# Band scores on 128 rows, band queries partly on GpSimd, gated tiles prepared two ahead, and the gated shared expert two blocks behind the routing

## The chip, the cores and the metric

The program runs on one core of one Trainium2 chip. The metric is the device time of one execution in microseconds (us); the time before is 2612.29 us, the median of three runs (2607.69 to 2615.93). The engines of the core are named as in the profile: PE is TensorE, DVE is VectorE, ACT is ScalarE, POOL is GpSimd, SP is SyncE (here it only issues DMAs). Each engine works through its own instructions in order, and waits on semaphores that the others raise.

## The reference

Six layers stand one after the other on a tensor of 4 x 1024 x 128. Layers 1 and 3 are the same gated mixture of experts, layers 4 and 6 another mixture (with SiLU), layer 2 an attention with a memory, layer 5 an attention over a band. The change touches layers 1, 3 and 5, cut here to what matters:

```python
# gated mixture (layers 1 and 3); xt is the layer-normalised x
idx = top_k(softmax(xt @ gate_w.T) + gate_b, 2)            # routing: 2 of 8 experts
h1, h3 = xt @ w1[e].T + b1[e], xt @ w3[e].T + b3[e]        # up, per expert
g, l = min(h[..., ::2], 7), clip(h[..., 1::2], -7, 7)      # h = h1 * h3
y = (g * sigmoid(1.702 * g) * (l + 1)) @ w2[e].T + b2[e]
out = sum of the two routed experts by weight + shared expert (same form, every token)

# band attention (layer 5), 8 heads of 16, a band of 32 positions to each side
Q, K = x_qk @ Wq.T + bq, x_qk @ Wk.T + bk
qn, kn = Q / norm(Q), K / norm(K)                          # per head
dist = sqrt(clip(2 * (1 - qn . kn), 0, 4))
attn = softmax(-0.5 * dist / 0.5) within the band
joint = softmax(Q) . softmax(K) over all pairs of positions # its entropy sets a gate
out = attn @ V, a curvature term of it, then @ Wo.T
```

## The kernel before

A token block is 512 tokens (`BLOCK`), so there are 8 trips (`TRIPS`). Each engine's list is written out by hand in the order in which it stands in the code; no scheduler moves it.

**Gated stage** (`gated_stage`, run twice; tensors `g_...`, `kg_...`). Phase one routes every block and computes the shared expert. For each block PE turns the tokens (L583) and makes the logits (L598), DVE finds the top two (`dve_top2`), counts them, and from the positions that PE adds up (`pe_positions`, L338 and L340) makes each token's slot (`dve_slots`, L347 to L351). POOL then scatters the block's rows to memory in expert order with 8 indirect DMAs (L360). The shared expert of a block is `above` on PE (12 products of 512 columns, L732 to L734), `third` and `sigmoid` on ACT, `products` (L934), `activate` (L939 to L945) and `add_shared` (L950) on DVE, `below` on PE (L740, L744). In trip j every engine works at the shared expert of block j and at the routing of blocks j+1 to j+3. Products run in a split precision: x and the weights are kept as a high part and a low part (`x_hi`, `x_lo`; up[..., 0] and up[..., 1]).

When all rows are scattered, the slots are read back as 39 tiles of 256 rows (`MAX_TILES`), each of one expert. Per tile: PE turns the rows (L457), ACT makes the high part (`tile_high`, L887), DVE the low part (`tile_low`, L1019) and copies the tile's expert's weights, both parts, 1024 columns (`tile_weights`, L1012); PE multiplies (L776 to L778); ACT adds the bias (L906); DVE multiplies (L1030), clips (L1034, L1040) and joins (L1044); ACT's sigmoid-like function is L912; PE projects down (L788, L792); ACT scales (L894), and POOL scatters the result with two indirect DMAs (L446). Rows, parts and weights are prepared one tile ahead.

**Band stage** (`band_attention_stage`). `band_queries` makes Q and K (tensors `bq_...`): in each of 8 trips DVE chooses the input (L2359, L2362), adds the bias (L2369), takes maxima and shifts (L2373, L2375), sums squares (L2379) and exponentials (L2385), and scales to softmax (L2391) and to unit length (L2401). It is DVE's list that runs without a gap. `band_entropies` (`be_...`) is the joint entropy. `band_windows` (`bw_...`) makes the band attention in 32 units, four to a trip: PE makes a unit's scores (L2629) as 16 products of 32 rows (two heads) and 64 columns, against a key tensor kept twice with every second head at zero; DVE clips them (L2754), ACT takes root and exponential (L2709, L2713), DVE masks (L2761), PE multiplies with the values (L2650) and runs a tail of four small steps (L2659, L2664, L2669, L2675). Scores run two trips ahead. SP loads the values at the start of the stage with 64 DMAs (L2607).

## Time and profile before

| what | value |
|---|---|
| median of the runs | 2612.29 us |
| the profiled execution, its own time | 2620.41 us |
| its span in the trace | 2618.6 us |
| PE busy | 2025.5 us, 77% |
| DVE busy | 1881.7 us, 72% |
| ACT busy | 1361.5 us, 52% |
| POOL busy | 1060.1 us, 40% |
| both gated stages | 32 to 311 us, 1060 to 1345 us |
| band queries | 1701 to 1795 us |
| band entropies | 1795 to 2117 us |
| band windows | 2117 to 2303 us |

The stages follow one another with a barrier between them, so a stage's own time is what a change in it can move; busy shares over the whole span mix stages with different limits. In the rows below, "remote" and "another core or an unknown queue" name a wait whose end the trace does not show; there is only one core here. "issue" is time in which the engine waited for nothing that the trace shows. PEclk is TensorE's granted clock: 1.0 is 2.4 GHz, 0.5 is 1.2 GHz.

### The profile page before, as it was taken

Reading aid. Unit: us, or ns where it says so; the run is one execution under the profiler, and the core shown is the slowest. Engines: PE = TensorE matmul, PEld = TensorE weight load, DVE = VectorE, ACT = ScalarE, POOL = GpSimd, SP = SyncE. Lnnn points to the kernel's source line nnn. Section 1 sums busy time; section 2 is a strip of 40 time slices with the busy share of each in tenths; the row PEclk is TensorE's granted clock in tenths of the full one; section 3 lists DMA queues with packets and bytes.
Section 4 is the critical chain, followed back from the end, with each engine's and each line's share of the span. In section 5 each row is a group of like instructions: output and inputs, shape, how many; then the busy total and the mean of one; then the engine's idle time right before and its main releaser. Section 6 shows DMA issues by size and latency. Waiting matters only on the chain. (4 is left out here: it accounts for less than half of the span.)

```text
span 2618.6 us, 85308 instructions
## 1 busy us (share of the span) xinstructions
PE 2025.5 (77%) x34490; PEld 1671.3 (64%) x34490; DVE 1881.7 (72%) x4442; ACT 1361.5 (52%) x2226; POOL 1060.1 (40%) x977
## 2 busy tenths in 40 slices
PE   3777579999999998567738898564666689859895
PEld 3566468888888887556626798453222268637895
DVE  4777579999999998677764443696999965454443
ACT  1545334444444444344526454256999955635452
POOL 3655544444444444464545466303100000035463
PEclk7779789999999999688969899676555555669997
DMA  5122400000000000012251222201333220031224
GB/s 123 38 84 76 134 3 1 0 0 0 0 0 0 0 0 2 22 58 77 72 154 42 73 78 65 66 0 32 61 52 63 49 63 9 3 90 41 87 78 120
DMA packets 112880, 125.48 MB, mean 48 GB/s; under 512 B 24248, under 2 KB 94504, under 8 KB 112064
## 3 DMA queue, kind: packets, MB, share of 16 engines
q1 hardware_dynamic: 91760, 84.85, 13.4%
q0 software_dynamic: 18176, 37.79, 4.3%
q8 instruction: 104, 1.70, 0.3%
q10 hardware_dynamic: 2768, 0.55, 0.2%
q14 instruction: 72, 0.59, 0.1%
HBM read 60.00 MB, written 46.20 MB: 41 GB/s over the span
## 5 line engine op out<-in xcount | busy, mean ns | idle before, releaser
L2548 DVE CUSTOM_DVE_ANT_0 be_logs<-be_joint,be_logs 128x1024 f32<-128x1024 f32 x256 | 293.3, 1220 | 10.2 <-ACT be_logs L2531 9.2
L2531 ACT ACTIVATE be_logs<-be_joint,b_tiny 128x1024 f32<-128x1024 f32 x256 | 283.8, 1114 | 19.6 <-PE be_joint L2516 11.9
L2516 PE MATMUL be_joint<-be_parts_k,be_parts_q 64*128 64x512 f32 x512 | 202.2, 789 | 109.6 <-DVE be_sums L2548 91.4
L446 POOL DMA_INDIRECT d_pairs<-s_y_tile,s_x_tiles x156 | 178.4, 1143 | 129.0 <-DVE s_y_tile L1404 101.8
L2516 PEld LDWEIGHTS be_joint<-be_parts_k,be_parts_q 64*128 64x128 f32 x512 | 73.7, 285 | 238.0 <-DVE be_sums L2548 216.5
L1764 POOL TENSOR_TENSOR m_roped_q<-m_raw_q,kg_xn 128x512 f32<-128x512 f32 x64 | 82.5, 1289 | 328.9 <-ACT m_raw_q L1686 328.9
L446 POOL DMA_INDIRECT d_pairs<-g_y_tile,g_x_tiles x156 | 160.7, 1030 | 134.6 <-ACT g_y_tile L894 97.2
L1404 DVE TENSOR_SCALAR s_y_tile<-s_ps_y,s_x_tiles 128x128 f32<-128x128 f32 x156 | 47.5, 346 | 148.6 <-PE s_ps_y L1238 82.2
L1238 PE MATMUL s_ps_y<-s_down,s_a_tile 128*128 x1248 | 151.7, 275 | 0.0
L1238 PEld LDWEIGHTS s_ps_y<-s_down,s_a_tile 128*128 128x128 f32 x1248 | 145.9, 192 | 0.0
L1515 PE MATMUL m_front<-m_xnT,m_w_rot 128*128 128x128 f32 x1024 | 143.4, 284 | 3.2 <-DVE m_turned_q L1820 3.2
L1314 ACT ACTIVATE s_a_tile<-s_ps_h,s_tile_bias 128x256 f32<-128x256 f32 x312 | 122.4, 475 | 34.5 <-PE s_ps_h L1221 34.4
L1515 PE MATMUL m_front<-m_xnT,kg_xn 128*128 128x128 f32 x1024 | 139.0, 284 | 0.6 <-ACT m_xnT L1671 0.6
L1515 PEld LDWEIGHTS m_front<-m_xnT,m_w_rot 128*128 128x128 f32 x1024 | 126.0, 194 | 7.6 <-DVE m_turned_q L1820 3.4
L1515 PEld LDWEIGHTS m_front<-m_xnT,kg_xn 128*128 128x128 f32 x1024 | 124.2, 195 | 6.8 <-DVE m_w_rot L1955 0.9
L2614 POOL MEMSET bw_padded<- 128x512 f32 x1 | 0.5, 524 | 277.4 <-POOLq L63 277.4
L776 PE MATMUL g_ps_h<-g_x_hi,g_up_tile 128*128 128x256 f32 x312 | 98.7, 316 | 15.8 <-DVE g_up_tile L1012 14.7
L1724 ACT COPY m_oT<-m_back 128x1024 f32<-128x1024 f32 x32 | 32.5, 1017 | 129.7 <-PE m_back L1614 129.7
L1219 PE MATMUL s_ps_h<-s_x_hi,s_up_tile 128*128 128x256 f32 x312 | 95.7, 307 | 3.7 <-DVE s_x_lo L1396 3.7
L1030 DVE SCALAR_TENSOR_TENSOR g_prod_tile<-g_ps_h,g_tile_bias,g_t_tile 128x256 f32<-128x256 f32 x156 | 68.0, 477 | 37.8 <-ACT g_t_tile L906 16.3
L1686 ACT COPY m_raw_q<-m_front 128x512 f32<-128x512 f32 x64 | 37.5, 585 | 109.3 <-PE m_front L1515 109.3
L2629 PE MATMUL bw_sim<-b_qnT,b_knT 32*128 32x64 f32 x1024 | 92.5, 404 | 1.6 <-PEq L63 1.6
(503 smaller groups left out, 6215.2 us busy)
## 6 DMA issues: line engine op xcount, KB each, us to landing
g_x_tiles<-d_rows SPq DMA_DIRECT2D x78, 132.0 KB
s_x_tiles<-d_rows SPq DMA_DIRECT2D x78, 132.0 KB
bw_v<-b_v SPq DMA_DIRECT2D x64, 68.0 KB, 2.1
d_rows<-d_rows SPq DMA_DIRECT2D x32, 132.0 KB
s_down<-L_ffn_We SPq DMA_DIRECT2D x16, 256.0 KB, 4.9
be_parts_q<-be_high_q SPq DMA_DIRECT2D x64, 64.0 KB, 2.3
be_parts_q<-b_soft_q SPq DMA_DIRECT2D x64, 64.0 KB, 2.3
be_parts_k<-be_high_k SPq DMA_DIRECT2D x60, 64.0 KB, 2.3
```

Of the source, the lines that this page charges most:

```text
L446: nc.gpsimd.indirect_dma_start(out=pairs[:, :], out_offset=bass.IndirectOffsetOnAxis(ap=x_tile[i % LOADS_AHEAD][:, h, D:D + 1].bitcast(U32 ...
L776: nc.tensor.matmul(h, up_tile[b][:, 0, m, part, :], x_hi[b][:, 0:SLOT_ROWS], start=(k % 2 == 0), stop=False, skip_group_check=True)
L1030: nc.vector.scalar_tensor_tensor(out=prod_tile[b][:, part, :], in0=ps_h[2 * b + 1][:, part * SLOT_ROWS:(part + 1) * SLOT_ROWS], scalar=til ...
L1219: nc.tensor.matmul(h, up_tile[b][:, 0, chunk], x_hi[b][:, 0:SLOT_ROWS], start=(k % 2 == 0), stop=False, skip_group_check=True)
L1238: last = nc.tensor.matmul(y, a_tile[b][:, k, h * P:(h + 1) * P], down[:, bass.ds(experts[i], 1), k * D:(k + 1) * D], start=False, stop=(k ...
L1314: nc.scalar.activation(a_tile[b][:, k, :], ps_h[2 * b + k // 2][:, (k % 2) * SLOT_ROWS:(k % 2 + 1) * SLOT_ROWS], ACT.Silu, bias=tile_bias[ ...
L1515: last = nc.tensor.matmul(front_ps[bank][:, k * P:(k + 1) * P], weights[:, column + k * P:column + (k + 1) * P], xnT[:, :], start=(k == 0) ...
L1764: nc.gpsimd.tensor_tensor(roped[k][:, part, :], raw[k][:, part, :], wide(cos).broadcast_to([P, 4, P]), ALU.mult).then_inc(s.cos_done, 1)
L2516: last = nc.tensor.matmul(joint_ps[k % DEPTH][:, a, :], parts[b % 2][0][rows, i * P:(i + 1) * P], parts[b % 2][1][rows, half * 512:(half + ...
L2531: nc.scalar.activation(logs[k % DEPTH][:, :, :], joint_ps[k % DEPTH][:, :, :], ACT.Ln, bias=A.tiny[:, :]).then_inc(s.log_ready, 1)
L2548: nc.vector.tensor_tensor_reduce(out=flat, in0=joint_ps[k % DEPTH][:, :, :].rearrange("p a j -> p (a j)"), in1=flat, scale=1.0, scalar=0.0 ...
L2629: last = nc.tensor.matmul(sim_ps[:, 2 * half + g, (r * BATCH + b) * SPAN:(r * BATCH + b + 1) * SPAN], A.knT[rows, r, b, 2 * SEG * pair:2 * ...
```

## The change

Four things change.

1. Gated phase one: the shared expert of block j is worked on in trip j+2 (`BEHIND = 2`), so trips 0 and 1 have routing alone, and two trips are added at the end. Six buffers hold the parts of x (`HELD`); three of them are the tiles' weight buffers. The table of tiles is finished before the last two shared blocks.
2. Gated tiles: three buffers, prepared two tiles ahead. DVE copies the high part of the weights alone (512 columns), ACT the low part.
3. Band queries: the choice's first product, the shift by the maximum and the scaling to unit length go from DVE to POOL; the loops are written out; the norm, softmax and PE steps are reordered around three buffers. ACT writes the keys once (factor -2) and not twice.
4. Band windows: a unit's scores are two products of 128 rows and 512 columns, against queries spread over 8 heads with zeros elsewhere (`spread_q`, two buffers). The spread queries are loaded by SP with 8 DMAs a trip, between the loads of values, which now come in four chunks into two halves of a buffer.

The diff, cut to its core:

```diff
+    BEHIND = 2
+    HELD = 6
 # PE, phase one
-            for j in range(TRIPS):
+            for j in range(TRIPS + BEHIND):
+                late = j - BEHIND
+                if j == TRIPS:
+                    dispatch.pe_tables(pe)
...
-                above(j, 0)
-                above(j, 1)
+                if late >= 0:
+                    above(late, 0)
+                    above(late, 1)
                 if j + 2 < TRIPS:
                     dispatch.pe_logits(pe, j + 2)
-                if j:
-                    below(j - 1)
+                if late > 0:
+                    below(late - 1)
 # PE, tiles
             turn_tile(0)
+            turn_tile(1)
             for i in range(MAX_TILES):
-                if i + 1 < MAX_TILES:
-                    turn_tile(i + 1)
+                if i + 2 < MAX_TILES:
+                    turn_tile(i + 2)
                 tile_above(i)
 # ACT, tiles
+            def tile_weights(i):
+                if i < len(up_tile):
+                    act.wait_ge(s.h_full[3], TRIPS)
+                wait(act, s.tile_h[1], i - 2)
+                nc.scalar.copy(up_tile[i % 3][:, 1, :, :, :]..., up[:, :, 1, :, :, :]...[:, bass.ds(experts[i], 1), :]).then_inc(s.tile_w_low, 1)
...
+                if 0 < i and i + 2 < MAX_TILES:
+                    tile_weights(i + 2)
 # DVE, phase one
-            for j in range(TRIPS):
+            for j in range(TRIPS + BEHIND):
+                late = j - BEHIND
...
-                products(j)
+                if late >= 0:
+                    products(late)
...
-                else:
+                elif j + 1 == TRIPS:
                     dispatch.dve_tables(dve)
+                    for e in range(4, 7):
+                        w_low(e)
+                elif j == TRIPS:
+                    dispatch.dve_addresses(dve)
 # DVE, tiles
-                nc.vector.tensor_copy(up_tile[i % 2][:, :, :, :, :]..., up[:, :, :, :, :, :]...)
+                nc.vector.tensor_copy(up_tile[i % 3][:, 0, :, :, :]..., up[:, :, 0, :, :, :]...)
 # band queries, POOL
+            def scale_plain(j):
+                wait(pool, s.xq_ready, j - 1)
+                nc.gpsimd.tensor_scalar(tmp[j % 2][:, :], A.xnT[:, j * BLOCK:(j + 1) * BLOCK], A.use_inv[:, 1:2], None, ALU.mult).then_inc(s.tmp_ready, 1)
+            def shift(j):
+                pool.wait_ge(s.max_ready, j + 1)
+                wait(pool, s.soft_ready, j - 1)
+                nc.gpsimd.tensor_tensor(vecs(shifted[j % 2]...), vecs(qks[j % 3]...), spread(vmax), ALU.subtract).then_inc(s.shift_ready, 1)
+            def units(j):
+                pool.wait_ge(s.rnorm_ready, j + 1)
+                wait(pool, s.unit_full, 2 * j)
+                for m in range(2):
+                    last = nc.gpsimd.tensor_tensor(heads(unit[:, :, m, :]), heads(qks[j % 3][:, :, m, :]), by_vec(rnorm[j % 2][:, :], m), ALU.mult)
+            for j in range(TRIPS):
+                if j:
+                    units(j - 1)
+                if j + 1 < TRIPS:
+                    shift(j + 1)
+                if j + 3 < TRIPS:
+                    scale_plain(j + 3)
 # band queries, DVE
+            for j in range(TRIPS):
+                if j + 1 < TRIPS:
+                    biased(j + 1)
+                norms(j)
+                softmaxes(j)
+                inverse_norms(j)
+                if j + 3 < TRIPS:
+                    choose(j + 3)
 # band windows, SP
+            def queries(j):
+                wait(sp, s.sim_full, UNITS * (j - 1))
+                if j == 1:
+                    sp.wait_ge(s.zeroed, 1)
+                for h in range(B_HEADS):
+                    rows = slice(B_DH * h, B_DH * (h + 1))
+                    sp.dma_start(spread_q[j % 2][rows, h, :, :], A.qnT[rows, j * GROUP:(j + 1) * GROUP, :]).then_inc(s.q_in[j % 2], 16)
+            def values(chunk):
+                wait(sp, s.o_full, CHUNK * (chunk - 1))
...
+            queries(1)
+            values(0)
+            queries(2)
+            values(1)
+            for j in range(3, TRIPS):
+                queries(j)
+                if j % 2 and j // 2 + 1 < CHUNKS:
+                    values(j // 2 + 1)
 # band windows, PE
-                for r in range(2):
-                    for b in range(BATCH):
-                        for g in range(2):
-                            rows = slice(32 * (2 * half + g), 32 * (2 * half + g + 1))
-                            last = nc.tensor.matmul(sim_ps[...64 columns...], A.knT[rows, r, b, ...], A.qnT[rows, 2 * pair:2 * pair + 2, seg], ...)
+                if n % UNITS == 0 and j:
+                    pe.wait_ge(s.q_in[j % 2], 16 * B_HEADS * (j // 2 + j % 2))
+                for b in (2 * half, 2 * half + 1):
+                    last = nc.tensor.matmul(sim_ps[:, b, :]..., A.knT[:, b, 2 * SEG * pair:2 * SEG * pair + P],
+                                            spread_q[j % 2][:, :, 2 * (pair % 2):2 * (pair % 2) + 2, seg], start=True, stop=True)
```

How the lists stand at three places. First SP's list in the band windows, before: `bw_v` are the values.

```order
L2472 DMA be_parts_k<-be_high_k 16x1024 x2
L2472 DMA be_parts_k<-b_soft_k 16x1024 x2
L2447 UNCONDITIONAL_BRANCH
L2600 UNCONDITIONAL_BRANCH
L2607 DMA bw_v<-b_v 32x4x136 x64
L2581 UNCONDITIONAL_BRANCH
```

And now; the spread queries of odd trips are `bw_spread_q`, of even trips `b_spread_q`.

```order
L2688 DMA bw_spread_q<-b_qnT 16x512 x8
L2696 DMA bw_v<-b_v 32x4x136 x16
L2688 DMA b_spread_q<-b_qnT 16x512 x8
L2696 DMA bw_v<-b_v 32x4x136 x16
L2688 DMA bw_spread_q<-b_qnT 16x512 x8
L2696 DMA bw_v<-b_v 32x4x136 x16
L2688 DMA b_spread_q<-b_qnT 16x512 x8
L2688 DMA bw_spread_q<-b_qnT 16x512 x8
L2696 DMA bw_v<-b_v 32x4x136 x16
L2688 DMA b_spread_q<-b_qnT 16x512 x8
L2688 DMA bw_spread_q<-b_qnT 16x512 x8
```

The third and fourth chunk of values stand ahead of the queries of trips 4 and 6, and each waits until the values before it have been used.

Second, ACT's list over two tiles of the first gated stage, before.

```order
L887 CAST g0_x_hi0<-g0_route_ps_x 128x256
L906 ACTIVATE g0_t3_tile1<-g0_ps_h2,g0_tile_bias 128x256 x2
L894 ACTIVATE g0_y_tile2<-g0_ps_y0,g0_x_tiles 128x128 x2
L912 ACTIVATE g0_sig_tile1<-g0_prod_tile1 128x256
L887 CAST g0_x_hi1<-g0_route_ps_l 128x256
```

And now, over the same two:

```order
L899 CAST g0_x_hi1<-g0_route_ps_x 128x256
L932 ACTIVATE g0_t3_tile1<-g0_ps_h2,g0_tile_bias 128x256 x2
L906 ACTIVATE g0_y_tile2<-g0_ps_y0,g0_x_tiles 128x128 x2
L918 ISA
L918 COPY g0_up_tile1<-g0_up 128x512
L940 ACTIVATE g0_sig_tile1<-g0_prod_tile1 128x256
```

Each tile has one copy of 512 columns more on ACT, between the scaling of an older tile and the function of this one.

Third, the end of DVE's phase one in the first gated stage, before. L967 to L973 below are L939 to L945 here, L962 is L934, L978 is L950, L949 is L921.

```order
L950 SCALAR_TENSOR_TENSOR X<-g_ps_y,X 128x512
L939 TENSOR_SCALAR kg_wide<-kg_wide 128x512
L941 TENSOR_SCALAR kg_wide<-kg_wide 128x512
L945 SCALAR_TENSOR_TENSOR kg_wide<-kg_wide 128x512
L510 TENSOR_SCALAR g_tile_expert<-g_route_ps_l 1x40
L511 SCALAR_TENSOR_TENSOR g_tile_row<-g_route_ps_l,d_full 1x40
L921 TENSOR_TENSOR g_up<-w_turned,g_up 128x512 x5
L567 TENSOR_LOAD g_tile_expert x2
```

And now:

```order
L510 TENSOR_SCALAR g_tile_expert<-g_route_ps_l 1x40
L511 SCALAR_TENSOR_TENSOR g_tile_row<-g_route_ps_l,d_full 1x40
L978 SCALAR_TENSOR_TENSOR X<-g_ps_y,X 128x512
L967 TENSOR_SCALAR kg_wide<-kg_wide 128x512
L969 TENSOR_SCALAR kg_wide<-kg_wide 128x512
L973 SCALAR_TENSOR_TENSOR kg_wide<-kg_wide 128x512
L962 SCALAR_TENSOR_TENSOR kg_wide<-g_ps_h,w_b,kg_wide 128x512 x2
L978 SCALAR_TENSOR_TENSOR X<-g_ps_y,X 128x512
L967 TENSOR_SCALAR kg_wide<-kg_wide 128x512
L969 TENSOR_SCALAR kg_wide<-kg_wide 128x512
L973 SCALAR_TENSOR_TENSOR kg_wide<-kg_wide 128x512
L949 TENSOR_TENSOR g_up<-w_turned,g_up 128x512 x2
```

The addresses of the tiles (L510, L511) now stand ahead of the shared expert of blocks 6 and 7.

## Rows read from the trace of the kernel before

**Rows 1.** Stage windows: start:end, length, busy PE, PEld, DVE, ACT, POOL, clock, DMA, GB/s
```profile
161.00:311.00 150.00, 108.79 (x737) 94.17 (x737) 106.25 (x271) 77.61 (x233) 81.48 (x78) 0.91 0.30 90
1701.00:1795.00 94.00, 61.05 (x244) 47.82 (x245) 85.43 (x110) 57.84 (x74) 0.91 (x4) 0.79 0.00 0
2117.00:2303.00 186.00, 166.20 (x3252) 145.65 (x3252) 86.44 (x104) 98.63 (x105) 1.41 (x5) 0.57 0.12 26
```

**Rows 2.** Timeline of POOL, phase one: start, length, idle before; then its waits
```profile
154.81 0.96 POOL L360 DMA_INDIRECT d_rows<-kg_xn,g_slot  x1 [0.31 <-issue]
...
POOL d_rows L360 <- DVE g_slot L351: 19.7, 7, 4.9
```

**Rows 3.** Timeline of PE and DVE at the end of phase one
```profile
137.69 0.37 DVE L351 CAST g_slot<-g_slotf 128x8 uint32<-128x8 f32 x1
...
139.91 0.79 PE L732 MATMUL g_ps_h<-g_x_hi,g_up 128*128 128x512 f32 x1
...
145.20 0.56 PE L740 MATMUL g_ps_y<-g_down_bias,d_ones_r 128*128 128x512 f32 x1
...
148.51 0.69 DVE L945 SCALAR_TENSOR_TENSOR kg_wide<-kg_wide 128x512 f32<-128x512 f32 x1
...
156.32 1.29 DVE L1012 CAST g_up_tile<-g_up 128x1024 fp32r x2 [3.91 <-issue]
...
161.18 0.55 PE L776 MATMUL g_ps_h<-g_x_hi,g_up_tile 128*128 128x256 f32 x1 [0.42 <-issue]
```

**Rows 4.** Gated tiles: two copies of DVE, an ACT wait, waits and groups
```profile
267.65 0.68 DVE L1012 CAST g_up_tile<-g_up 128x1024 fp32r x1
...
270.36 0.68 DVE L1012 CAST g_up_tile<-g_up 128x1024 fp32r x1
...
ACT g_t_tile L906 <- remote: 18.9, 11, 2.7
...
L843 ACT CAST g_up<-w_turned 128x512 fp32r<-128x512 f32 x18 | 10.9, 604 | 5.1 <-PEq L63 5.1
...
L776 PEld LDWEIGHTS g_ps_h<-g_x_hi,g_up_tile 128*128 128x128 f32 x312 | 61.2, 196 | 29.1 <-DVE g_up_tile L1012 24.6 <-issue 4.5
```

**Rows 5.** Band queries, DVE: one step in two trips, and a group
```profile
1727.79 1.22 DVE L2369 TENSOR_TENSOR bq_qk<-bq_qk_ps,b_qk_bias 128x1024 f32<-128x1024 f32 x1
...
1739.02 1.22 DVE L2369 TENSOR_TENSOR bq_qk<-bq_qk_ps,b_qk_bias 128x1024 f32<-128x1024 f32 x1
...
L2401 DVE TENSOR_TENSOR bq_unit<-bq_qk,bq_rnorm 128x512 f32<-128x512 f32 x14 | 9.1, 688 | 0.2
```

**Rows 6.** Memory stage: DVE and POOL on the same microsecond, and DVE alone
```profile
601.67 1.27 POOL L1764 TENSOR_TENSOR m_roped_q<-m_raw_q,kg_xn 128x512 f32<-128x512 f32 x1 [9.75 <-ACT m_raw_q L1686]
601.70 1.79 DVE L1887 TENSOR_TENSOR m_u<-m_v,m_held 128x512 f32<-128x512 f32 x1
...
620.77 0.69 DVE L1887 TENSOR_TENSOR m_u<-m_v,m_held 128x512 f32<-128x512 f32 x1
```

**Rows 7.** Band windows: scores and tail on PE, curvature copies on DVE, SP's issues
```profile
2191.91 2.22 PE L2629 MATMUL bw_sim<-b_qnT,b_knT 32*128 32x64 f32 x32
2192.02 0.16 DVE L2777 COPY b_curv<-bw_tail 128x4 f32<-128x4 f32 x1 [1.51 <-PE bw_tail L2669]
...
2196.07 8.93 PE L2629 MATMUL bw_sim<-b_qnT,b_knT 32*128 32x64 f32 x96
...
2207.82 1.97 PE L2664 MATMUL bw_tail<-bw_outT,b_w1T 128*64 128x512 f32 x2
...
2212.61 0.16 DVE L2777 COPY b_curv<-bw_tail 128x4 f32<-128x4 f32 x1 [1.45 <-PE bw_tail L2669]
...
2118.10 45.63 SPq L2607 DMA_DIRECT2D bw_v<-b_v  x64
...
1834.61 2.42 SPq L2472 DMA_DIRECT2D be_parts_q<-be_high_q  x4
...
bw_v<-b_v SPq DMA_DIRECT2D x64, 68.0 KB, 2.1
```

More of the change, by code:

```diff
@@ L978, in _ @@
             dispatch.dve_bias(dve)
-            for j in range(TRIPS):
+            for j in range(TRIPS + BEHIND):
+                late = j - BEHIND
                 if j and j + 1 < TRIPS:
@@ L2306, in turn_softs @@
                     last.then_inc(s.soft_full, 1)
-            def trip(j, p):
-                if not (isinstance(j, int) and j == TRIPS - 1):
-                    products(j + 1, 1 - p)
+            products(0)
+            products(1)
+            totals(0)
+            for j in range(TRIPS):
+                if j + 2 < TRIPS:
+                    products(j + 2)
+                if j:
+                    turn_units(j - 1)
+                if j + 1 < TRIPS:
+                    totals(j + 1)
@@ L2395, in units, with inverse_norms @@
-            def units(j, p):
+            def inverse_norms(j):
                 dve.wait_ge(s.root_ready, j + 1)
-                nc.vector.reciprocal(rnorm[:, :], root[:, :]).then_inc(s.rnorm_ready, 1)
-                dve.wait_ge(s.rnorm_ready, j + 1)
-                wait(dve, s.unit_full, at(j, 2, 0))
-                for m in range(2):
-                    last = nc.vector.tensor_tensor(heads(unit[:, :, m, :]), heads(qks[p][:, :, m, :]), by_vec(rnorm[:, :], m), ALU.mult)
-                last.then_inc(s.unit_ready, 1)
@@ L2404, in trip @@
-            def trip(j, p):
-                more = not (isinstance(j, int) and j == TRIPS - 1)
-                if more:
-                    choose(j + 1)
-                norms(j)
-                softmaxes(j, p)
-                if more:
-                    shift(j + 1, 1 - p)
-                units(j, p)
-            choose(0)
-            shift(0, 0)
-            in_trips(dve, trip)
+                wait(dve, s.unit_ready, j - 1)
+                nc.vector.reciprocal(rnorm[j % 2][:, :], root[:, :]).then_inc(s.rnorm_ready, 1)
```

286 lines of the change are left out of this document (163 added, 123 removed).

## The prediction

> **What bounds the kernel now.** I read the page first: PE is busy 77% of the span, DVE 72%, and no engine is full, so the bound changes from stage to stage. Then the windows by stage [rows 1]. In 161 to 311 (one gated tile loop and its ends) PE shows 108.79 of 150 us and DVE 106.25: neither full, a loop held by its hand-overs. In 1701 to 1795 (band queries) DVE shows 85.43 of 94: DVE-bound. In 2117 to 2303 (band windows) PE shows 166.20 of 186 at a clock of 0.57: PE-bound and mostly at 1.2 GHz. Last the timelines of those stretches. Barriers part the stages, so what each stage gains adds up. The sum is made against the profiled execution, 2620.4 us (span 2618.6), which is 8.1 us above the median of the runs.
>
> **Gated phase one: 0.** POOL waited seven times for slots, 19.7 us in all, and its last scatter ended at 154.81 + 0.96 = 155.8 [rows 2]. In the new order the routing of a block doesn't stand behind the shared expert of the block before, most of all in trips 0 and 1. The last slots were made at 137.7 [rows 3]; I put them at about 131 (two trips without a shared block, some 3.7 us of DVE each, an estimate), and the scatters' end, with the seven waits shortened, at about 142. That does not start the tiles, as the shared work now ends the phase. Before, half of one block stood behind the last slots: 12 products from 139.91 to 145.20 (5.3 us), then `below` and DVE's `activate`, closed at 148.51 + 0.69 = 149.2; that is 11.5 us behind the slots. Now DVE's list has the shared expert of three more blocks there, PE's the same. One block costs some 5.3 x 2 of PE and 5 to 6 of DVE, much of it beside routing until trip 7; behind the slots I count 20 us on DVE and 22 on PE. That gives 131 + 22 = 153, with small waits 152 to 156. Behind it stand the low weights of two experts (1.3), the 3.91 us of issue before DVE's first tile copy at 156.32 (addresses are read into registers) and the first tile's steps, together about 8. The first tile product comes at 161.5 against 161.18 [rows 3]. What POOL gains, PE and DVE give back: 0 per stage, between 3 gained and 7 lost; if POOL did end the phase now, 3 is all there is, as DVE would reach its first tile copy no earlier.
>
> **Gated tiles: 16 in two stages.** DVE's copies of a tile's weights stand 2.71 us apart where nothing stalls (267.65 to 270.36), against 150 / 39 = 3.8 with the loop's start and end counted [rows 1, 4]: about 1 us a tile is waiting. Removed: half of DVE's 0.68 copy, so some 0.34 a tile; and with two tiles ahead, PE's waits for this copy, 24.6 us over both loops, 0.32 a tile [rows 4]. Added: one copy of 512 columns a tile on ACT; the same shape in the set-up takes 0.604 [rows 4]. ACT shows 77.61 of 150 us, so there is room for 39 x 0.60 = 24, but it stands between the scaling of an older tile and the function DVE's join waits for, so some of it enters the chain. ACT's 11 waits of up to 2.7 us, 18.9 in this loop, whose end no row explains [rows 4], stay, and PE needs the bias step behind them. If all went to the chain the gain would be 39 x 0.34 = 13 a stage; if ACT's copy outweighed it, 39 x (0.60 - 0.45) = 6 lost. I take 0.2 a tile, 8 a stage: range -6 to +12 each.
>
> **Band queries: 12.** DVE's trip takes 11.23 (1727.79 to 1739.02), without a gap. Off DVE go the shift (128x1024; it is the shape of the bias step at 1.22), two scalings of 0.69 and the choice's product (at most 0.69 for 512 columns; I take 0.5) [rows 5]: 1.22 + 1.38 + 0.5 = 3.1, so 8.1 of 11.23 stay. POOL's price: a 128x512 operation of two SBUF inputs takes 1.27 there [rows 6], so the shift about 2.5, the scalings 2.5, the choice's between nothing and 1.3: 6 in a trip of 8, hidden by itself. But POOL and DVE disturb each other: DVE's two-input L1887 takes 1.79 beside a POOL operation that started 0.03 before it, and 0.69 alone [rows 6], 1.1 more, nearly the rest of POOL's 1.27. DVE keeps such steps here. With one meeting a trip it is 8.1 + 1.1 = 9.2; I take 9.3: 8 x 1.9 = 15.5, less 3 for a start and an end that lean on POOL. Range -6 (POOL's and DVE's two-input steps always exclude each other: 8.1 + 3 meetings of 1.1 and hand-overs, 12) to +22 (none).
> The Trainium skill, "SBUF — State Buffer", section "Who interferes with whom", says that a DVE instruction with two SBUF inputs and a GpSimd instruction that reads SBUF lock each other out for the whole instruction, and that reductions never take part. The trace agrees with the first half, with 1.1 us for one meeting; by the rule with every one of POOL's 6 us met by such a step the trip would be longer still, the rival E below.
>
> **Band entropies: 0.** Their arithmetic is unchanged; zeroing the spread buffer on POOL (0.91 us busy in 94 before [rows 1]) and eight DMAs stand beside 320 us of other work.
>
> **Band windows: 3, from 38 gained and 35 lost.** A trip takes 20.6 (2192.02 to 2212.61): scores 2.22 + 8.93 = 11.15, 9.45 for the rest. The first unit's 32 records take 2.22 and the other three 8.93 / 3 = 2.98 each [rows 7]; the window's clock of 0.57 [rows 1] is a mix of its two levels, 2.4 and 1.2 GHz, and I read the first as the one and the others as the other. A unit is now two products of 128 rows and 512 columns; the tail's one such product (L2664, two records) takes 1.97 in the same trip, at the lower level as well [rows 7]. So a unit costs 3.94 at 1.2 GHz, and by halving about 1.97 at 2.4 (an estimate). Which clock? The tiles' window, PE's steady work on 128 rows, stands at 0.91; the window of 32-row work stands at 0.57, though PE is busier in it (166.20 of 186 against 108.79 of 150) [rows 1]. I take the high clock for most of it. A trip is then 4 x 1.97 + 7.0 = 14.9 (the rest at the faster clock, between 9.45 and half of it), a gain of 5.7 in six trips, 34, and 4 on the first eight units. ACT, 98.63 / 8 = 12.3 a trip, lies below that.
> Lost: the wait for SP. It issues values at 45.63 / 64 = 0.71 a DMA and 16-partition pieces at 2.42 / 4 = 0.61, landing 2.1 later [rows 7]. First: queries(1) and 16 values stand ahead of queries(2), 8 x 0.61 + 16 x 0.71 + 8 x 0.61 + 2.1 = 23 us from the start, where PE has work for 16 (eight units): 7 lost; queries(3) behind 16 more values, 3. Later, the third chunk of values waits for the values' products two trips back, and queries(4) stand behind it: 16 x 0.71 + 8 x 0.61 + 2.1 = 18.3 from that wait's end, where PE has some 6 of its own work: 12.4 lost; and again at queries(6). Sum 7 + 3 + 2 x 12.4 = 35. Range: -15 (half of the higher clock's gain lost as well) to +40 (no stall).
> Against this change speaks the Trainium skill, "TensorE: Matmul & The Clock Gate", Part 3, "The mechanism": small products in different groups of 32 rows run at the same time in the array. By it the old form hid part of its 16 products, and the new one gives that up for full rows of zeros. The trace agrees in so far as a unit of 1024 columns in 32-row products takes 2.98 at 1.2 GHz, where the same 1024 columns in full rows take 3.94.
>
> **Sum.** 0 + 16 + 12 + 0 + 3 = 31: 2620.4 - 31 = 2589.4, and less the 8.1 of the profiled execution, 2581.
>
> **Rivals.**
> B, PE does not stall on SP. For it: SP's list is empty otherwise, and four trips' work of other engines lies between. Against: the prices above, and the values' wait that queries(4) stand behind. 2581 - 35 = 2546.
> E, the lock eats the band queries: POOL's five instructions a trip meet DVE's two-input steps. For it: 1.79 against 0.69 [rows 6]. Against: DVE's trip also has maxima, and steps that read PSUM. The 12 go: 2593. The page on SBUF named above makes this its plain case.
> D, ACT paces the tile loop. For it: its unexplained 18.9 and 0.60 more a tile [rows 4]. Against: 77.61 of 150 busy. With 0.15 a tile more, 78 x 0.15 = 12 lost instead of 16 gained: 2609, no change to be measured.
> C, slower: PE's clock stays at 1.2 GHz in the band windows. Place: scores of all 32 units. Price: 3.94 - 2.98 = 0.97 a unit, more where a unit ran at the high clock (3.94 - 2.22): trips of 4 x 3.94 + 9.45 = 25.2 against 20.6, six of them 28, and 8 x 0.97 = 8 on the first units; the stalls for SP, with more work of PE to cover them, 20. Together 56 lost where I had 3 gained: 2581 + 59 = 2640. It decides as soon as more than about half of PE's time there is at 1.2 GHz. For it: 0.57 before, and each stall makes PE idle ahead of the next units. Against: 0.91 in the tiles.
>
> **How the numbers follow.** Forecast 0.45 (2568 to 2596 on its own: each stage off by its smaller bounds), B 0.20, E 0.13, D 0.12, C 0.10. 0.3% is 7.8 us, about what can be told from no change; same is 2604.5 to 2620. Forecast, B and E are faster, 0.78, with a fourth of D's chance 0.81; the rest of D is same, 0.09; C is slower, 0.10. The range, 2540 to 2615, takes in B and D and leaves C out.
>
> **What would show it.** Phase one: POOL's waits for slots gone, its last scatter near 142, yet the first tile product near 161; if it comes at 155, my count of shared work is too high. Tiles: period of DVE's copy about 3.2 in the mean, no PE wait for the weights; ACT's copy near 0.60. Band queries: trips of 9.3, with two-input DVE steps of 1.8 where POOL's began first. Band windows: PEclk above 0.8 and units of about 2 us; PE waiting for `bw_spread_q` and `b_spread_q` ahead of units 8, 16 and 24. The forecast is wrong if units take 3.9 (then C), if no such waits stand there (then B), or if ACT shows no idle time in the tiles (then D).

## The result, and the profile after

The changed kernel takes 2634.3 us, the median of 21 runs (2620.0 to 2651.9); the kernel before took 2619.9 in 21 runs beside it (2607.7 to 2628.6). The ratio is 1.006, with a 95% interval of 1.0044 to 1.0075: some 15 us slower, where 31 us faster was forecast. The forecast was 2581 us with a range of 2540 to 2615: the time lies outside the range, and the sign is the other one. The profiled execution of the changed kernel has a span of 2629.4 us, 10.8 above that of before.

Where the 10.8 us come from, read from the first and last instruction of each stage in the two traces:

| stretch | before | after | forecast saving | measured saving |
|---|---|---|---|---|
| gated layer 1, to the start of the last scatter of results | 301.6 | 307.3 | 8 | -5.7 |
| gated layer 3, first scatter of rows to last of results | 254.7 | 260.7 | 8 | -6.0 |
| band: first `bq_qk` to first product of the entropies | 110.7 | 92.5 | 12 | 18.2 |
| band entropies, first to last product | 298.0 | 298.1 | 0 | -0.1 |
| band windows, last product of the entropies to last of the tail | 184.5 | 201.7 | 3 | -17.2 |

The sum is -10.8. That it meets the whole exactly is luck: the memory layer, which the change does not touch, is 3.6 us shorter in this profile, and three other stretches that no line holds are 1.0 to 1.4 us longer each, so no line is sure to better than some 4 us. The queries' line leaves out their start, which is 1.4 us longer, as DVE now waits for POOL's first product; 17 us remain. In the five profiles of the experiments below that have the new band stage this stretch takes 94.4 to 96.3 us and not 92.5, so the queries' gain is nearer to 14 than to 17.

The windows by stage of the changed kernel; the columns are those of [rows 1].

```profile
161.00:311.00 150.00, 107.29 (x737) 99.74 (x737) 97.17 (x273) 95.06 (x272) 76.38 (x78) 0.86 0.24 72
1711.00:1795.00 84.00, 55.46 (x256) 44.09 (x256) 69.12 (x82) 56.32 (x73) 46.49 (x34) 0.83 0.00 1
2108.00:2312.00 204.00, 144.82 (x2358) 85.55 (x2358) 87.63 (x107) 97.58 (x105) 4.87 (x6) 0.73 0.15 33
```

In the tiles' window (161 to 311) DVE's busy time fell by 9 us and ACT's rose by 17 (the prediction had 13 and 24 for the whole loop, with 0.34 and 0.60 us a tile; DVE's copy went from 0.68 to 0.42, so 0.26 left it). The granted clock of the window fell from 0.91 to 0.86, and the loop is no shorter. In the band windows PE's busy time fell from 166 to 145 us in a stage that is 17 us longer: PE now waits.

The band queries came out better than forecast. DVE's and POOL's timelines of one trip of the changed kernel (start, length, idle before):

```profile
1732.98 1.22 DVE L2448 TENSOR_TENSOR bq_qk<-bq_qk_ps,b_qk_bias 128x1024 f32<-128x1024 f32 x1
1734.23 1.22 DVE L2453 TENSOR_REDUCE bq_vmax<-bq_qk 128x64 f32<-128x1024 f32 x1
1735.36 1.21 DVE L2458 TENSOR_REDUCE bq_sumsq<-bq_square 128x64 f32<-128x1024 f32 x1
1736.61 0.91 DVE L2460 TENSOR_SCALAR bq_sumsq<-bq_sumsq 128x64 f32<-128x64 f32 x1
...
1741.51 1.21 DVE L2448 TENSOR_TENSOR bq_qk<-bq_qk_ps,b_qk_bias 128x1024 f32<-128x1024 f32 x1
...
1732.58 2.42 POOL L2415 TENSOR_TENSOR bq_unit<-bq_qk,bq_rnorm 128x512 f32<-128x512 f32 x2 [2.10 <-DVE bq_rnorm L2476]
1735.53 1.94 POOL L2409 TENSOR_TENSOR bq_shifted<-bq_qk,bq_vmax 128x1024 f32<-128x1024 f32 x1 [0.53 <-DVE bq_vmax L2453]
1737.44 1.57 POOL L2404 TENSOR_SCALAR bq_tmp<-b_xnT,b_use_inv 128x512 f32<-128x512 f32 x1
```

The trip is 1741.51 - 1732.98 = 8.53 us, against 11.23 [rows 5] and a forecast of 9.3. POOL's steps of 2.42 and 1.94 us lie beside DVE's bias step, which reads one input from PSUM, and beside reductions; those DVE steps keep their 1.2 us. DVE's steps with two SBUF inputs fall into POOL's idle time but for their last half microsecond, so the meeting of two-input steps [rows 6] that I had put into every trip does not come. Another one does: L2460, a small step with one input, takes 0.91 us beside POOL's shift. It is L2381 of the kernel before, and its group there and here reads

```profile
L2381 DVE TENSOR_SCALAR bq_sumsq<-bq_sumsq 128x64 f32<-128x64 f32 x8 | 1.6, 195 | 0.3
L2460 DVE TENSOR_SCALAR bq_sumsq<-bq_sumsq 128x64 f32<-128x64 f32 x8 | 7.4, 927 | 0.3
```

So POOL's work does cost DVE 0.73 us in every trip, in a step that the prediction did not count.

### The profile page after: what moved, and what is told of

It is laid out like the page before. It is cut to its first block and busy times, and to the rows that moved or that the text cites. A ratio compares the mean times of both kernels' runs of the same rounds, so it can differ in the third digit from the quotient of the medians.

```text
span 2629.4 us, 83712 instructions
## 1 busy us (share of the span) xinstructions
PE 1991.7 (76%) x33594; PEld 1617.6 (62%) x33594; DVE 1841.9 (70%) x4409; ACT 1382.8 (53%) x2288; POOL 1120.5 (43%) x1017
## 5 line engine op out<-in xcount | busy, mean ns | idle before, releaser
L446 POOL DMA_INDIRECT d_pairs<-g_y_tile,g_x_tiles x156 | 152.6, 978 | 166.5 <-ACT g_y_tile L906 125.8
L1066 DVE SCALAR_TENSOR_TENSOR g_prod_tile<-g_ps_h,g_tile_bias,g_t_tile 128x256 f32<-128x256 f32 x156 | 68.0, 477 | 63.1 <-PE g_ps_h L783 18.8
L1806 POOL TENSOR_TENSOR m_roped_k<-m_roped_k,m_turned_k 128x512 f32<-128x512 f32 x64 | 96.2, 1518 | 6.2 <-DVE m_turned_k L1857 5.1
L797 PE MATMUL g_ps_y<-w_turned,g_a_tile 128*128 x312 | 60.3, 322 | 49.2 <-DVE g_a_tile L1080 37.0
```

The lines of the kernel that those rows point to most:

```text
L446: nc.gpsimd.indirect_dma_start(out=pairs[:, :], out_offset=bass.IndirectOffsetOnAxis(ap=x_tile[i % LOADS_AHEAD][:, h, D:D + 1].bitcast(U32 ...
L1066: nc.vector.scalar_tensor_tensor(out=prod_tile[b][:, part, :], in0=ps_h[2 * b + 1][:, part * SLOT_ROWS:(part + 1) * SLOT_ROWS], scalar=til ...
L1806: nc.gpsimd.tensor_tensor(roped[k][:, part, :], roped[k][:, part, :], turned[k][:, part, :], ALU.add).then_inc(s.rope_done, 1)
```

## The experiments

All ratios are against the kernel before on the same chip, with 95% intervals. "Mean per tile" is from the first to the last of DVE's 39 product steps, divided by 38, in the two gated layers. For the old loop it is 3.37 and 3.40 in the kernel before, 3.37 and 3.23 in `band_only`, 3.35 and 3.28 in `band_queries_first`, 3.32 and 3.28 in `band_pool_queue`: 3.33 over the eight. For the new loop it is 3.42 and 3.53 in the changed kernel and 3.45 and 3.44 in `g_only`. One loop's mean moves by 0.1 and more between profiles, so a difference of 0.1 is read from several of them.

**The change in its two halves.** `g_only` is the kernel before with the new gated stage, `band_only` with the new band stage.

```diff
 # g_only
-def gated_stage(...):    as before
+def gated_stage(...):    as changed
 # band_only
-band_projections, band_queries, band_entropies, band_windows    as before
+band_projections, band_queries, band_entropies, band_windows    as changed
```

> The kernel before with the changed gated stage alone, used by both gated layers. Theory (the traces of before and after, read stage by stage): the gated layers lost 5.5 and 6 us, so ratio 1.004 (1.002 to 1.006), some 11 us slower, most of it in the tile loops, whose mean per tile stays at 3.4 us although the undisturbed trip is 2.44 instead of 2.71. Rival (the gated change is neutral and the loss in the one profile is scatter): 0.999 to 1.001.

> The kernel before with the changed band stage alone (queries, entropies and windows). Theory: queries gain 17 us, windows lose 17, so ratio 0.999 to 1.002. Rival (the windows' loss comes from what stood ahead of them, not from the change): faster, 0.994.

Measured: `g_only` 1.0067 (1.0039 to 1.0095), `band_only` 1.0003 (0.9984 to 1.0021). The band stage's gain and loss cancel, as read from the traces, and all of the loss is the gated stage's; it is 17 us, a little more than the 11 read from one pair of traces.

**SP's queue in the band windows.** First the changed kernel: PE's timeline with the scores (L2730, four records a unit) and the trips' marks (L2769, one step of the tail a trip), then the group of the scores in the trips of even number.

```profile
2136.64 6.19 PE L2730 MATMUL bw_sim<-b_spread_q,b_knT 128*128 128x512 f32 x8 [8.89 <-DMA b_spread_q<-b_qnT]
...
2180.72 6.33 PE L2730 MATMUL bw_sim<-b_spread_q,b_knT 128*128 128x512 f32 x8 [8.88 <-DMA b_spread_q<-b_qnT]
...
2192.80 1.79 PE L2769 MATMUL bw_tail<-b_w2T,bw_hid 64*128 64x1 f32 x8
2194.52 3.78 PE L2730 MATMUL bw_sim<-b_spread_q,b_knT 128*128 128x512 f32 x4
...
2201.49 3.60 PE L2730 MATMUL bw_sim<-bw_spread_q,b_knT 128*128 128x512 f32 x8
...
2213.65 1.86 PE L2769 MATMUL bw_tail<-b_w2T,bw_hid 64*128 64x1 f32 x8
...
2231.41 6.58 PE L2730 MATMUL bw_sim<-b_spread_q,b_knT 128*128 128x512 f32 x8 [9.05 <-DMA b_spread_q<-b_qnT]
...
2243.75 1.56 PE L2769 MATMUL bw_tail<-b_w2T,bw_hid 64*128 64x1 f32 x8
...
L2730 PE MATMUL bw_sim<-b_spread_q,b_knT 128*128 128x512 f32 x64 | 45.2, 868 | 28.4 <-DMA b_spread_q<-b_qnT 26.8 <-PEq L63 1.6
```

Three waits of 9 us stand ahead of units 8, 16 and 24, the places the prediction named. The two units right behind such a wait take 6.3 us for eight records; with the clock at 2.4 GHz eight records take 3.60. Two short waits, 1.2 us together, stand ahead of units 4 and 12, so the waits for spread queries are 28 us in all. A trip with a wait lasts 2243.75 - 2213.65 = 30.1 us, the one without 20.9.

`band_queries_first` moves the values behind the queries that they held up:

```diff
             for j in range(3, TRIPS):
                 queries(j)
-                if j % 2 and j // 2 + 1 < CHUNKS:
-                    values(j // 2 + 1)
+                if j in (5, 7):
+                    values(j // 2)
```

> As band_only, but in SP's list of the band windows the third and fourth chunk of values stand behind the spread queries of trips 5 and 7 and no longer ahead of those of trips 4 and 6. Theory (SP's queue stalls PE): of the three stalls of 9 us the second and third go, trips 4 and 6 of the windows get as short as their neighbours (18.5 to 21 us and not 29), the stage is 18 to 24 us shorter than in band_only (the clock stays up as well), ratio about 0.992. Rival (another engine holds the trip at its 20 us on the mean, ScalarE or VectorE): the stalls go and other waits take their place, under 6 us gained.

Measured: 0.9897 (0.9865 to 0.9928); the stage takes 170.5 us against 196.4 in `band_only`, 26 less where 18 to 24 were expected. Two of the three long waits are gone (18 us; 7.9 of 26.2 are left), and the scores' busy time fell from 80.3 to 70.9 us. The rival, another engine at 20 us a trip, falls.

`band_pool_queue` gives the spread queries of trips 2 to 7 a queue of their own (the edit against `band_only`; the semaphores that go with it are left out):

```diff
 # SP
             queries(1)
-            values(0)
-            queries(2)
-            ...
+            for chunk in range(CHUNKS):
+                values(chunk)
 # POOL
+            for j in range(2, TRIPS):
+                wait(pool, s.sim_full, UNITS * (j - 1))
+                for h in range(B_HEADS):
+                    pool.dma_start(spread_q[j % 2][rows, h, :, :], A.qnT[rows, j * GROUP:(j + 1) * GROUP, :])
```

> As band_queries_first, but GpSimd's queue issues the spread queries of trips 2 to 7, and SP's list has those of trip 1 and then all values. Theory (SP's queue was the one stall left, 7.9 us ahead of unit 8): that stall falls to 0 to 3 us, the windows' stage is 4 to 8 us shorter than the 170.5 of band_queries_first, ratio 0.987 against its 0.990. Rival (GpSimd's issues of about 1 us each, or later landings, come too late in every trip): PE waits for spread queries in most trips, and the stage is as long or longer.

Measured: 0.9851 (0.9827 to 0.9875); the stage takes 156.5 us, 14 less again, where 4 to 8 were expected for a last wait of 7.9. POOL's eight issues take 3.8 us together, where the rival had 1 us each. `y8_band` and `y8_all` below have the same band stage and take 150.6 and 158.9 us in it, so a stage's length is good to some 5 us in one profile. Of this kernel, the same group and the stage's window (2090 to 2249):

```profile
L2693 PE MATMUL bw_sim<-b_spread_q,b_knT 128*128 128x512 f32 x64 | 35.2, 697 | 3.8 <-issue 2.2 <-PEq L63 1.6
```

```profile
2090.00:2249.00 159.00, 125.06 (x2358) 74.40 (x2358) 87.56 (x108) 97.72 (x105) 27.86 (x54) 0.83 0.18 42
```

No wait for a DMA is left in the group, the same 64 records take 35.2 us and not 45.2, and the clock of the stage is 0.83 where it was 0.73 in the changed kernel and 0.57 before. So 28 us of waits cost the stage 196.4 - 156.5 = 40 us. The other 12 are PE's own time: it is busy 138 us of the stage in `band_only` and 125 here with the same products, as the products behind each wait run at the lower clock. With the 28 us that is the whole, within what one profile can tell, so little is left over for a chain that has to fill again.

**The two halves of the gated change.** `g_dve_weights` is `g_only` with ScalarE's copy given back to VectorE:

```diff
 # ACT, tiles
-                if 0 < i and i + 2 < MAX_TILES:
-                    tile_weights(i + 2)
 # DVE, tiles
-                nc.vector.tensor_copy(up_tile[i % 3][:, 0, ...]
+                nc.vector.tensor_copy(up_tile[i % 3][:, :, ...]
```

> As g_only, but VectorE copies both parts of a tile's weights and ScalarE none; three buffers and two tiles ahead stay. Rival A (ScalarE's added copy holds the tile loop): the mean per tile falls below 3.37 us, towards 3.1, the kernel at least 6 us faster than g_only. Theory P (stalls that no engine's own work sets hold the loop): the undisturbed trip is 2.71 again, the mean stays at 3.4 to 3.5, within 4 us of g_only.

Measured: 1.0022 (1.0002 to 1.0042), mean per tile 3.36 and 3.34 us, in `g_only` 3.45 and 3.44. By its own bounds rival A holds (below 3.37, and 12 to 15 us faster than `g_only`), though barely and not "towards 3.1", and theory P's bound of 4 us falls. ScalarE's copy cost 0.1 us a tile, 8 us in both layers by the tile means and 12 by the ratios, more than half of the loss. Giving it back does not bring the loop below the 3.33 of the old one, so what P says of the stalls is not touched by this.

`g_phase_one` also takes the tiles one ahead again, so that only the new first phase is left (the core of the edit, on `g_dve_weights`):

```diff
 # PE, tiles (ACT's tile_high and DVE's tile_low, tile_weights likewise)
-                if i + 2 < MAX_TILES:
-                    turn_tile(i + 2)
+                if i + 1 < MAX_TILES:
+                    turn_tile(i + 1)
```

> The kernel before with the gated stage of the change, but its tiles prepared one ahead again and their weights copied by VectorE alone: the new first phase with the old tile loop. Theory 1 (the new first phase costs 2 to 3 us a stage, the tile loop's change the rest of g_only's 0.67%): ratio 1.002, first tile product step 2 to 3 us later than with the old first phase, mean per tile 3.3 to 3.4. Rival (all of the loss is the tile loop's, the phase is neutral as predicted): 0.9995 to 1.0005.

Measured: 1.0028 (1.0011 to 1.0045), some 7 us, with a mean per tile of 3.42 and 3.35. The ratio fits theory 1 and shuts out the rival. The other sign that theory 1 named is not in this run's own profile: from the first scatter of rows to DVE's first tile product it takes 113.0 and 115.7 us in the two layers, the kernel before 115.3 and 115.5. That stretch moves by 5 us and more between profiles of the same phase, so only the mean of many tells: over the eight kernels of this text with the old first phase it is 114.1 and 112.4, over the eight with the new one 116.1 and 116.8. So the new first phase costs 2 to 4 us a layer. No gain from preparing tiles two ahead is seen: `g_dve_weights` and `g_phase_one` differ by less than their intervals.

**What holds the tile loop.** Of the changed kernel, the last product of a tile on PE, DVE's step L1066 that needs it, PE's and POOL's steps near, and the waits in 170 to 300:

```profile
194.75 0.28 PE L783 MATMUL g_ps_h<-g_x_lo,g_up_tile 128*128 128x256 f32 x1
195.24 0.42 DVE L1048 CAST g_up_tile<-g_up 128x512 fp32r x1
198.97 0.88 DVE L1066 SCALAR_TENSOR_TENSOR g_prod_tile<-g_ps_h,g_tile_bias,g_t_tile 128x256 f32<-128x256 f32 x2 [3.31 <-issue]
...
200.98 1.22 PE L797 MATMUL g_ps_y<-w_turned,g_a_tile 128*128 x4 [3.37 <-DVE g_a_tile L1080]
...
191.74 0.98 POOL L446 DMA_INDIRECT d_pairs<-g_y_tile,g_x_tiles  x1 [3.51 <-ACT g_y_tile L906]
...
198.19 0.96 POOL L446 DMA_INDIRECT d_pairs<-g_y_tile,g_x_tiles  x1 [0.31 <-issue]
202.56 0.97 POOL L446 DMA_INDIRECT d_pairs<-g_y_tile,g_x_tiles  x1 [3.41 <-ACT g_y_tile L906]
...
POOL d_pairs L446 <- ACT g_y_tile L906: 59.5, 15, 22.9
...
PE g_ps_y L797 <- DVE g_a_tile L1080: 19.7, 18, 3.5
```

By the records of the engines the inputs of L1066, PE's products and ACT's bias step, were there at 195.4, and none of the views says why the step starts 3.5 us later. What came late is told under "What the scatters hold back" below. PE, next in the chain, then waits 3.37 us, and its clock falls (the granted clock is the third number from the end):

```profile
195.00:199.00 4.00, 2.61 (x21) 2.28 (x19) 0.69 (x3) 1.44 (x5) 3.08 (x4) 1.00 0.27 83
199.00:203.00 4.00, 2.02 (x9) 2.03 (x10) 3.86 (x12) 2.98 (x9) 0.59 (x2) 0.57 0.29 84
203.00:207.00 4.00, 4.00 (x23) 4.00 (x22) 2.70 (x8) 2.80 (x8) 2.52 (x3) 0.58 0.10 33
```

In the kernel before such stalls come about every third tile, 10 to 11 us apart (in `g_phase_one`, which has the old loop's order, DVE's trips in layer 1 run 2.7, 2.8, 5.0 for a long stretch); there many fall on ACT [rows 4]. In the new loop two trips of three are late: much of layer 3 of `g_only` runs 2.4, 4.4, 3.9, again 10.7 us for three. `before_direct` and `g_direct` write the results with plain DMAs to rows in order, in place of the scatters; the results then do not land at their tokens.

```diff
-                dispatch.pool_tile_back(pool, i, K.pairs, x_tile, y_tile)      # two indirect DMAs
+                    nc.gpsimd.dma_start(out=K.pairs[SLOT_ROWS * i + P * h:SLOT_ROWS * i + P * (h + 1), :],
+                                        in_=y_tile[i % Y_TILES][:, h, :]).then_inc(s.y_sent[i % Y_TILES], 16)
```

> The kernel before, but in the gated stages GpSimd writes the tiles' results to consecutive rows with plain DMAs in place of the indirect scatters (the results do not land at their tokens). Question: what makes the stalls of 1 to 3 us that come about every third tile (every 10 to 11 us) and that no engine's own work explains. Theory S (the scatters, through their descriptors or their semaphores): the mean per tile falls from 3.34 to under 2.9 us, near the undisturbed 2.71. Rival L (the loads of rows, or PE itself): it stays within 0.1 of 3.34.

> g_only with the same plain DMAs in the gated stages in place of the scatters (the results do not land at their tokens). Theory S: the mean per tile falls from 3.45 to under 2.7, near the undisturbed 2.44, and below that of before_direct by 0.2 to 0.3: the tile loop's change would pay without the stalls. Rival L: it stays at 3.4 or more, and no better than before_direct.

Measured, in one run each: 2547.0 and 2531.4 us, where the kernel before ran at 2605.3 (2592.1 to 2612.2). The mean per tile is 2.71 and 2.70 in `before_direct`, 2.42 and 2.41 in `g_direct`. Theory S holds. Of `g_direct`, DVE's copies and the window 170 to 250:

```profile
199.33 0.42 DVE L1051 CAST g_up_tile<-g_up 128x512 fp32r x1
...
201.78 0.42 DVE L1051 CAST g_up_tile<-g_up 128x512 fp32r x1
...
204.22 0.42 DVE L1051 CAST g_up_tile<-g_up 128x512 fp32r x1
```

```profile
170.00:250.00 80.00, 80.00 (x624) 74.34 (x625) 77.72 (x231) 79.89 (x231) 36.20 (x66) 1.00 0.41 122
```

Without the scatters PE and ACT are full and DVE nearly, at the full clock, and a trip is 2.44 us: the new loop is 0.29 us a tile shorter than the old one without them (2.42 against 2.71). The scatters take that and more. The 15.6 us between the two runs fit: 0.29 us over 78 tiles are 22.6 gained, less some 7 for the new first phase.

**Through what the scatters stall the loop.** `y8_before`, `y8_new`, `y8_band` and `y8_all` have eight result buffers; they are the kernel before, `g_only`, `band_pool_queue`, and the whole change with the queue of `band_pool_queue`.

```diff
-Y_TILES = 5
+Y_TILES = 8
```

> The kernel before with eight buffers for the tiles' results in place of five (Y_TILES, in the gated and the SiLU stages). The scatters make the stalls; question: through what. Theory R (the ring: a result's buffer is free only when the scatter five tiles back has landed, 4.1 to 8.5 us behind its issue): the gated tile loop's mean falls from 3.34 to under 2.9 us, ratio below 0.99. Rival Q (GpSimd's queue itself: its scatters hold something that the other engines need while they run): the mean stays at 3.3 to 3.4.

> g_only with eight result buffers. Theory R: the mean per tile falls to 2.5 (GpSimd's two scatters of 1.26 us are then the longest trip), ratio below 0.985. Rival Q: it stays at 3.4 to 3.5, ratio near g_only's 1.0067.

> band_pool_queue with eight result buffers, the gated stage as before. Theory R: 0.975 or less. Rival Q: 0.985 as band_pool_queue.

> The whole change with GpSimd's queue for the spread queries of the band windows and eight result buffers. Theory R: 0.97 or less, below y8_band, since the new tile loop's trip of 2.45 us pays once the stalls are gone. Rival Q: 0.992, the band stage's gain less the 0.67% of the new gated stage.

Measured: 1.0003 (0.9978 to 1.0028), 1.0101 (1.0069 to 1.0132), 0.9866 (0.9825 to 0.9907) and 0.9899 (0.986 to 0.9938). The mean per tile is 3.43 and 3.37 in `y8_before`, 3.38 and 3.45 in `y8_new`. Theory R falls; the ring of results has slack. Rival Q's numbers come: the scatters hold something that the others need. (The 4.1 to 8.5 us of R's text are the landings of the loads that read the results back. The views list no landing of a scatter; in the packed trace the packets of a scatter's queue end some 2 us behind its start, 32 packets a scatter, the last of a row from 198.19 at 200.24.)

`loads9` shortens the ring of row buffers, `direct_busy` makes POOL as busy as with scatters:

```diff
 # loads9
-LOADS_AHEAD = 12
+LOADS_AHEAD = 9
 # direct_busy, on g_direct, ahead of each tile's two DMAs
+                for k in range(2):
+                    pool.wait_ge(s.filled, 1 + 2 * i + k)
+                    nc.gpsimd.tensor_tensor(filler[:, 1, :], filler[:, 0, :], filler[:, 0, :], ALU.add).then_inc(s.filled, 1)
```

> The kernel before with nine buffers for the tiles' rows in place of twelve, in the gated and the SiLU stages. A load of rows waits until the scatter of the tile that had the buffer has landed. Theory W (this ring sets the pace of the tile loop): the mean per tile rises from 3.34 by a quarter or more, above 4 us. Otherwise (the ring has slack): 3.3 to 3.5.

> g_direct, with two additions of 128x256 elements, both inputs in SBUF, on GpSimd ahead of each tile's two plain DMAs (the results do not land at their tokens): GpSimd is then as busy per tile as with the scatters, about 2.4 us. Theory O (GpSimd's occupancy, or its reading of SBUF, holds the other engines): the stalls come back, mean per tile above 3 us. Theory D (something of the scatters alone, their descriptors or their landing): mean stays at 2.4 to 2.6.

Measured in `loads9`, one run: 3.39 and 3.39 us a tile; this ring has slack as well. In `direct_busy`, one run: 3.08 and 3.11 us a tile, by the number theory O. But the shape is another: no stall of 10 us rhythm, nearly each trip 3.1, and DVE busy for 68.5 of 70 us. DVE's and POOL's timelines of `direct_busy`, one trip:

```profile
201.83 1.46 POOL L732 TENSOR_TENSOR g_filler<-g_filler 128x256 f32<-128x256 f32 x2
203.82 1.09 POOL L736 DMA_DIRECT2D d_pairs<-g_y_tile  x2 [0.54 <-ACT g_y_tile L916]
...
201.85 0.76 DVE L1080 TENSOR_SCALAR g_linear_tile<-g_prod_tile 128x256 f32<-128x256 f32 x1
202.53 0.28 DVE L1086 TENSOR_SCALAR g_gate_tile<-g_sig_tile 128x256 f32<-128x256 f32 x1
202.85 0.72 DVE L1090 SCALAR_TENSOR_TENSOR g_a_tile<-g_linear_tile,g_gate_tile 128x256 f32<-128x256 f32 x1
```

Beside POOL's additions the clip L1080 takes 0.76 us and the join L1090 0.72; the same two take 0.29 and 0.42 in `g_direct` and in the changed kernel, beside its scatters. These 0.77 us a tile cover the 0.66 by which the trip grew: DVE, the fullest engine, got slower in every trip. The scatters' stalls are of another kind: no DVE step gets longer, one starts late. Result buffers, row buffers and POOL's busy time alone are excluded.

**What the scatters hold back.** The packed trace also has the moments at which semaphores were raised, which the views do not print. L1066 needs the semaphore that PE raises with the last product of the tile, the record 194.75 to 195.03 above. DVE's wait for it runs from 195.16 to 198.93, and the semaphore's event stands at 198.89. PE's next four events, for steps recorded up to 197.5, come in a heap at 200.37 to 200.56, when the packets of POOL's last scatter have ended (200.24). ACT's events in the same stretch are on time. The same count for the window 175 to 245 of six runs; "late" is the time from the end of the last record that raises the semaphore to its event, which is the least it can be:

| run | PE's events | over 0.5 us late | latest, us | ACT's and DVE's events | latest, us |
|---|---|---|---|---|---|
| the kernel before | 66 | 40 | 3.48 | 170 | 0.01 |
| the changed kernel | 62 | 29 | 4.69 | 173 | 0.01 |
| `g_dve_weights` | 74 | 36 | 2.19 | 178 | 0.01 |
| `before_direct` | 102 | 0 | 0.02 | 332 | 0.01 |
| `g_direct` | 115 | 0 | 0.02 | 402 | 0.01 |
| `direct_busy` | 88 | 0 | 0.02 | 311 | 0.01 |

(Some events are missing from the traces: PE raised 80 in the changed kernel's window.) All thirteen kernels with the scatters show it, and in the band entropies of the changed kernel, which have none, 216 of PE's events are at most 0.02 us late. So the other engines stall because PE's semaphores come late, and that goes with the scatters. That sets a pace of its own: POOL writes three tiles with six scatters, one behind the other (191.74 to 199.15, 7.4 us), many of PE's semaphores of that time come through only at its end, and POOL then waits for the next results (3.4 us), 10.8 us for three tiles. The rows of six start 10.5 us apart in `g_phase_one` (178.5, 189.0, 199.5, 210.0) and 10.7 to 10.8 apart in `g_only` (182.4, 193.2, 204.0, 214.7), though the undisturbed trips are 2.71 and 2.44. That this cycle sets the pace is read from these traces; no run changed the number of scatters in a row. What in a scatter delays PE's semaphores, its descriptors or its writes, is not told apart, nor whether the semaphores alone or the products' own ends are late, as the ends of products are modelled; the next products do start on time, 195.8 to 197.2.

## Why the prediction was wrong

**Gated phase one.** Forecast 0, between 3 gained and 7 lost a layer; measured 2 to 4 lost, inside the range. The last scatter ended at 150.3 and not 142 (four waits for slots of 14.7 us are left of the seven of 19.7 [rows 2]), yet PE's first tile product came at 162.8, against 161.5 forecast and 161.2 before: what POOL gained did not reach the tiles, as said.

**Gated tiles: the first step that failed.** Forecast 8 gained a layer; `g_only` has 3.45 and 3.44 us a tile against 3.33, 4 to 5 lost a layer. The terms were near one by one: DVE's undisturbed trip fell from 2.71 to 2.44 (0.27, forecast 0.34), PE's waits for weights are gone, ACT's copy (0.66 us, forecast 0.60) entered the chain. What failed is the sentence that ACT's 18.9 us of unexplained waits "stay" as a fixed amount. They were part of the pace, not a cost beside it: PE's semaphores come late while POOL scatters, and when the trip got shorter the stalls grew until three tiles took 10 to 11 us as before. The prediction had the sign in hand, "about 1 us a tile is waiting" (0.66 when counted from product to product); I treated it as room that a shorter trip would use. ACT's copy then cost 0.1 a tile on top. Rival D priced the loops at 12 lost, and 10 came: ACT's copy is 8 of it. But D had ACT pace the loop; ACT shows 95.06 busy of 150 us, and without that copy there is still no gain. That D's number is near is luck in part.

**Band queries.** Forecast 12, measured 17 in the profile of the changed kernel and 13 to 15 in the five others. Off DVE went what was counted. The term that was too pessimistic is the one meeting a trip of 1.1 us; it did not occur as drawn, and the one that did, POOL's shift beside the small step L2460, costs 0.73. Rival E falls. The Trainium skill, "SBUF — State Buffer", section "Who interferes with whom", says that reductions never contend with GpSimd and that a second SBUF input contends with GpSimd's reads; the traces agree with both here: reductions beside POOL stay at 1.21 us, and in `direct_busy` the two-input join goes from 0.42 to 0.72.

**Band windows: the second step that failed.** Forecast 3 gained as 38 less 35; measured 17 lost. The three stalls stood where they were put, and were even shorter: 28 us against 35. Two sizes were off. The gain without stalls is not 38 but 184.5 - 156.5 = 28 (26 to 34 with `y8_all` and `y8_band`): in most trips one unit of four takes 3.6 to 3.8 us and not 1.8 also without waits, the length that goes with the lower clock, and a trip is 15 to 19 us and not 14.9. And the price of a stall is not its length: 28 us of waits cost 40 in the comparison of `band_only` and `band_pool_queue`, 45 in that of the changed kernel and `band_pool_queue`. 28 - 45 = -17 (the two are one difference split in two, so that they add up proves nothing). Rival C's 2640 us is near the 2634.3 measured, but by luck: the clock did not stay low (0.73 against 0.57) and the windows lost 17 us and not 56. Right in C is that behind each stall the next two units ran at the lower level, 6.2 to 6.6 us for eight records against 3.60. Rival B, no stall, is what `band_pool_queue` built: 28 us below before in the stage.

**The sum.** Forecast 0 + 16 + 12 + 0 + 3 = 31. Measured -6 (phase one, both layers), -10 (tiles), +17, 0, -17: together -16, where the many runs have 0.6%; with 14 for the queries it is -19, and no term is sure to better than 3 to 5 us. 47 us are missing: 26 of them in the tiles, 20 in the windows, 6 in the first phase, and 5 came back from the queries. The chance of 0.10 for slower hung on the clock alone; D and a dearer stall in the windows, each within its own bounds (the windows' went to -15), had not been put together. The part of the change that pays is the band stage with POOL's queue for its spread queries: 0.9851, 39 us below the kernel before.

## What to carry to other kernels

When a loop's mean lies well above its undisturbed trip and no row explains the difference, find what makes the difference before making the trip shorter: replace the suspect (here the scatters) by something plain and see whether it goes, and look whether a semaphore came later than the step that raises it ended. Price a wait of PE by its length and by the lower clock of the products behind it (here 40 us for 28), and give loads that one engine needs every trip a queue with nothing ahead of them that waits for something later.

## What the runs showed of the hardware that was not expected

- While GpSimd's indirect scatters run, semaphores that TensorE raises come up to 4.7 us after the recorded end of its products (29 of 62 events over 0.5 us late in the changed kernel, 40 of 66 before), those of VectorE and ScalarE within 0.01 us. With plain DMAs from the same queue none is late, and the loops take 2.41 to 2.71 us a tile in place of 3.23 to 3.53.
- POOL issues eight plain DMAs of 16 partitions in 3.8 us, 0.48 each, where SP takes 0.61 [rows 7].
- Steps of POOL with two SBUF inputs made one-input steps on VectorE longer too: an addition made a clip of 128x256 take 0.76 us in place of 0.29, the shift of the band queries made a step of 128x64 take 0.93 in place of 0.20.
